# First tile of a chunked scan: seven source levels scaled on VectorE straight from SBUF, two on GpSimd

### What is the reference?

```python
# H = 32 heads of HEAD_DIM 8, R = 2, chunks of 128 rows, L0_attn_x is (1, 2048, 128)
xg = (lam * dt)[..., None, None] * xh
xb = ((1.0 - lam) * dt * alpha)[..., None, None] * x_prev
cum = jnp.cumsum(ch(log_dA), axis=2)
dmat = exp(where(mask, cum[l] - cum[m], NEG))          # decay from row m to row l, per head
sg = einsum('bclgn,bcmgrn->bclmgr', Cc, Bgc) * SCALE
sb = einsum('bclgn,bcmgrn->bclmgr', Cc, Bbc) * SCALE
y_intra = einsum(sg, dg, xgc) + einsum(sb, dg, xbc)
st = einsum(dec_end, Bgc, xgc) + einsum(dec_end, Bbc, xbc)
_, Sprev = jax.lax.scan(step, zeros, (cdec, st))       # state from chunk to chunk
y_inter = SCALE * einsum('bclgn,bclge,bcgenp->bclgep', Cc, dec_in, Sprev)
y = _rms((y_intra + y_inter) * silu(z)) @ W_out
```

### What does the change do?

For tile 0 alone, VectorE scales the seven levels 8 down to 2 (`first_scaled`), reading the scales from `source_scale` in SBUF, and GpSimd scales levels 0 and 1. ScalarE's first copy of scales to PSUM is gone, and its copy for tile 1 no longer waits for VectorE's scaling of tile 0. All other tiles are split as before.

```diff
+FIRST_BY_DVE = 7
...
         # ScalarE
-            def first_scales():
-                nc.scalar.activation(scale_bank, p.es[:, LEV + 2 - BY_DVE:LEV + 2, 0, :], ACT.Copy).then_inc(S("first_scales_out"), 1)
-
             def scales_out(c):
-                if c == 0:
-                    p.after(a, "b_scaled_dve", 0)
...
-            first_scales()
             turned(0)
...
         # VectorE
+            def first_scaled():
+                for level in range(FIRST_BY_DVE):
+                    ins = scale(nc.vector, 0, 0, LEV + 1 - level, p.es[:, LEV + 1 - level, 0, :])
+                ins.then_inc(S("b_scaled_dve"), 1)
+
             def scaled(c, k):
-                if c:
-                    p.after(v, "b_scales_out", c - 1)
-                else:
-                    v.wait_ge(S("first_scales_out"), 1)
+                p.after(v, "b_scales_out", c - 1)
...
-            scaled(0, 0)
+            first_scaled()
             masked(0, 0)
...
         # GpSimd
-            def sources(c, k):
+            def sources(c, k, n=LEV + 2 - BY_DVE):
                 p.after(g, "b_terms", c - 2)
-                for level in range(LEV + 2 - BY_DVE):
+                for level in range(n):
                     ins = scale(nc.gpsimd, c, k, level, p.es[:, level, c, :])
...
-            sources(0, 0)
+            sources(0, 0, LEV + 2 - FIRST_BY_DVE)
```

### What did one profiled run look like?

How to read it: one execution, slowest core, us unless ns; L and a number is a source line. 1 busy time by engine, 2 the same in 40 slices (tenths; PEclk the granted TensorE clock), 3 DMA queues, 4 the chain that set the end, 5 groups by cost and what they waited for, 6 DMA issues and landing times. The chain is left out here.

```text
span 639.0 us, 8313 instructions
## 1 busy us (share of the span) xinstructions
PE 516.6 (81%) x2607; PEld 416.0 (65%) x2607; DVE 399.3 (62%) x967; ACT 239.2 (37%) x565; POOL 269.1 (42%) x275
## 2 busy tenths in 40 slices
PE   3976719999999999577899999978799887398840
PEld 2643317888878787355688887846589776397740
DVE  4548986898989987675443626178912535555427
ACT  2773711122122332335423344452057547054423
POOL 0005642878778787256233353230002001367733
PEclk9997858999999999768999999978969895599985
DMA  7000010000000000040000000060000002111222
GB/s 254 2 1 0 0 42 1 2 0 1 1 1 1 1 0 1 26 139 2 0 2 0 0 0 0 1 270 2 0 1 2 0 11 74 34 43 55 51 81 80
DMA packets 17431, 18.86 MB, mean 30 GB/s; under 512 B 4240, under 2 KB 14608, under 8 KB 17008
## 3 DMA queue, kind: packets, MB, share of 16 engines
q1 hardware_dynamic: 15920, 15.36, 7.2%
q0 software_dynamic: 1472, 3.02, 1.8%
HBM read 14.77 MB, written 3.60 MB: 29 GB/s over the span
## 5 line engine op out<-in xcount | busy, mean ns | idle before, releaser
L824 PE MATMUL terms_psum<-x_scaled,scores 128*128 128x256 f32 x512 | 115.6, 379 | 1.2 <-DVE terms L916 1.2
L824 PEld LDWEIGHTS terms_psum<-x_scaled,scores 128*128 128x128 f32 x512 | 95.1, 191 | 13.1 <-issue 1.4
L690 POOL TENSOR_TENSOR x_scaled<-x_heads,source_scale 128x512 f32<-128x512 f32 x64 | 66.7, 1074 | 8.3 <-PEq L145 8.3
L272 POOL TENSOR_TENSOR x_res<-x_res,layer_out 128x128 f32<-128x128 f32 x48 | 22.8, 504 | 105.0 <-ACT layer_out L265 104.8
L1072 PE MATMUL hidden_psum<-hidden_high,mlp_weights_high 128*128 128x512 f32 x128 | 51.8, 405 | 7.7 <-ACT gelu_out L1143 3.6
L1072 PE MATMUL hidden_psum<-hidden_low,mlp_weights_high 128*128 128x512 f32 x128 | 50.5, 394 | 0.0
L1072 PE MATMUL hidden_psum<-hidden_high,mlp_weights_low 128*128 128x512 f32 x128 | 50.4, 394 | 0.0
L690 DVE TENSOR_TENSOR x_scaled<-x_heads,scale_psum 128x512 f32<-128x512 f32 x80 | 49.0, 677 | 0.0
L889 DVE TENSOR_TENSOR terms<-terms_psum,target_scale 128x768 f32<-128x768 f32 (+1 forms) x32 | 34.7, 1085 | 18.7 <-PE terms_psum L829 18.7
L681 POOL TENSOR_TENSOR terms<-terms 128x768 f32<-128x768 f32 x15 | 27.2, 1815 | 39.7 <-DVE terms L889 39.7
L1889 ACT ACTIVATE expert_hidden<-slot_up_psum,slot_vecs 128x128 f32<-128x128 f32 x92 | 26.2, 367 | 45.5 <-PE slot_up_psum L1848 45.5
(11 more groups left out here) (297 smaller groups left out, 1197.8 us busy)
## 6 DMA issues: line engine op xcount, KB each, us to landing
expert_w<-in_ew1T SPq DMA_DIRECT2D x1, 2048.0 KB, 7.6
expert_w<-in_ew2T SPq DMA_DIRECT2D x1, 2048.0 KB, 12.0
x_res<-in_L_attn_x SPq DMA_DIRECT2D x4, 256.0 KB, 3.5
level_mask<-in_level_masks SPq DMA_DIRECT2D x1, 1024.0 KB, 10.5
mlp_late_weights<-in_h1T SPq DMA_DIRECT2D x1, 1024.0 KB, 5.1
mlp_late_weights<-in_h2T SPq DMA_DIRECT2D x1, 1024.0 KB, 9.0
rows<-payload SPq DMA_DIRECT2D x2, 512.0 KB, 3.2
layer_out<-routed SPq DMA_DIRECT2D x4, 256.0 KB, 3.7
```

The source lines that it names most:

```text
L272: self.nc.gpsimd.tensor_tensor(self.x[:, c, :], self.x[:, c, :], self.ao[:, c, :], ALU.add).then_inc(self.sem("x_added"), 1)
L690: return engine.tensor_tensor(heads(xs[:, k, level, :]), heads(p.xb[:, c, :]), e, ALU.mult)
L824: nc.tensor.matmul(p_terms[:, l, :], gm[:, k, j, r, :], xs[:, k, j, r * DI:(r + 1) * DI], start=(n == 0), stop=(n == len(parts) - 1))
```

### How long did it take before?

| what | value |
|---|---|
| median time | 640.78 us |
| profiled execution: its own time, its span | 640.78 us, 639.0 us |
| mean granted TensorE clock | 0.897 |
| TensorE busy, whole span | 516.6 us (81%) |
| VectorE, ScalarE, GpSimd busy | 399.3, 239.2, 269.1 us |
| stretch 86.00 to 100.60 us (start of the scan), 14.60 us | TensorE 6.30, VectorE 9.31, GpSimd 8.29 us busy, clock 0.50 |
| stretch 100.60 to 113.00 us, 12.40 us | TensorE 12.40, VectorE 10.12, GpSimd 1.82 us busy, clock 0.99 |
| stretch 113.00 to 250.00 us (the scan), 137.00 us | TensorE 136.53, VectorE 122.23, GpSimd 108.92 us busy, clock 1.00 |

### What did the forecast say?

The scan's start was taken to bound, as TensorE, nearly always busy from 113 to 250 us, cannot catch up. 90.71 + 10.08 + 0.69 = 101.5 us, 7.2 us later; 640.8 + 7.2 = 648.0 us, range 644.6 to 650.0 us.

### Did it help?

Change in run time: +0.62%.

The changed kernel takes 646.43 us (median of 6 runs, 643.94 to 647.08), the kernel before 642.56 us (6 runs, 639.86 to 643.55; the 640.78 us given above was the median of 3 of them). The ratio is 1.0062, with a 95% interval of 1.0036 to 1.0089: slower by 4.0 us, or 2.3 to 5.7 us. The medians themselves lie 3.9 us apart. The profiled execution took 646.58 us, with a span of 644.7 us.

What follows compares the result with a forecast made beforehand.

Steps and rivals of the forecast that it cites:

- The wait for ScalarE's copy of the scales: Start of the scan: removing ScalarE's copy to PSUM is worth almost nothing; VectorE begins at 91.25 us right behind its memset.
- Two more levels on VectorE: Tile 0, start of scan: two more scalings cost VectorE 1.4 us if it goes ahead and GpSimd yields.
- The engines take turns, six times: Start of scan: VectorE's SBUF scalings alternate with GpSimd's two of tile 0 and four of tile 1, from 90.71 us.
- A turn lasts 1.68 us: Each VectorE and GpSimd pair at the scan's start repeats every about 1.68 us; six make 10.08 us.
- VectorE ends 7.2 us later, and so does all of the scan: VectorE's scalings end at 101.5 us against 94.25 us; masks, scores and all of the scan move with them.
- All of it reaches the end: Whole kernel: the 7.2 us delay at the scan's start adds fully to the total, 640.8 to 648.0 us.
- The rival: Start of scan: VectorE pays only 1.4 us, GpSimd's later wait absorbs its side; about 642.2 us, within 0.5%, chance 0.12.

### Why was the prediction right on the direction, the cause and the range, and 3.2 us too high on the loss?

The main cause: while GpSimd multiplies from SBUF, a VectorE product with both inputs in SBUF takes turns with it. Each pair of instructions then takes about 1.48 us, where VectorE alone needs 0.60 to 0.68 us. The seven first scalings took 9.07 us from SBUF and 4.20 us with only their scales moved back to PSUM. Run beside each other, the changed kernel took 646.24 us, the one with the scales back in PSUM 643.56 us, and the kernel before the change 642.28 us. Everything behind the scalings shifted, as TensorE is busy for 136.53 of 137.00 us in the rest of the scan.

The total of 648.0 us missed the measured 646.43 us by only 1.6 us, and that is in part luck. The forecast loss was 7.2 us and the measured one 4.0 us, 3.2 us less. But the forecast stood on 640.8 us for the kernel before, which further runs put at 642.56 us, and the two errors offset each other. On its own base, a loss of 4.0 us would have given 644.8 us, just inside the range of 644.6 to 650.0 us. Of the 3.2 us, 1.2 us are the size of a turn, 0.4 us the idle time ahead of the masks, both shown below, and 1.7 us stay open (the parts are rounded).

- *The wait for ScalarE's copy of the scales is worth nothing.* Right. VectorE started 0.20 us behind the start of its memset with the copy and 0.20 us without it.
- *Two more levels on VectorE would by themselves cost 1.4 us; the two fewer on GpSimd give nothing.* Right in kind. With seven levels from PSUM, where the engines do not collide, VectorE took 4.20 us against 3.00 for five, so 1.2 us, and the masks came only 0.8 us later. Before the change VectorE had stood idle for 0.31 us ahead of the masks, waiting for the first scores; its longer work filled that. That kernel took 643.56 us, ratio 1.0014 (0.9984 to 1.0045), no measurable loss. GpSimd, the engine relieved, waited 17.77 us for its next work in the changed kernel.
- *The engines take turns, six times, as GpSimd goes on to tile 1 at once.* Right. With GpSimd held back until VectorE was through, most of VectorE's scalings took 0.68 us again, all seven 5.57 us, and the kernel 642.94 us, ratio 1.0017 (0.9996 to 1.0037). With only the scales' place changed and five levels as before, it took 645.42 us, ratio 1.0044 (1.0023 to 1.0066).
- *A turn lasts 1.68 us.* Here the sum was off. That figure came from another product of 512 columns, which takes GpSimd 1.27 us by itself; the scaling takes it 1.07 us. GpSimd's scalings started 1.48 us apart in the changed kernel (90.9 to 96.8 us in four steps), so six turns took 1.2 us less than predicted, and the whole ran 9.61 us from GpSimd's start to the end of VectorE's last scaling, not the predicted 10.8 us. GpSimd's two products by themselves, in the trace of the kernel before (the second row in ns: least, median, most):

```profile
68.86 1.27 POOL L521 TENSOR_TENSOR rotation<-proj_rest,d_sin 128x512 f32<-128x512 f32 x1 [5.58 <-DVE proj_rest L517]
```

```profile
L690 POOL TENSOR_TENSOR x_scaled<-x_heads,source_scale x64: 1063/1072/1084, 90.7 to 249.9; 128x512 f32<-128x512 f32 x64
```

- *VectorE ends 7.2 us later, and so does all of the scan.* Counted from the memset, VectorE ended its scalings 6.07 us later (9.27 us against 3.20), by the smaller turn. The masks came only 5.69 us later (9.20 us against 3.51), as the step leaves out the 0.31 us for which VectorE had waited ahead of them. The first terms came 15.39 us behind the memset, in two traces of the changed kernel, instead of 9.72 or 9.73 us, in three of the one before: 5.67 us later.
- *All of it reaches the end.* Open. The total rose by 4.0 us, interval 2.3 to 5.7 us, which just reaches 5.67 us. The places where a part might return are TensorE's rise to its full clock in the first terms (7.1 to 8.7 us for the same 32 matmuls, in one and the same kernel) and the layers behind the scan (376.2 and 380.3 us in two traces of the changed kernel, 379.5, 381.4 and 380.4 us in three of the kernel before). They scatter by as much as the missing 1.7 us. The spans of the first trace of each, 639.0 and 644.7 us, do lie 5.7 us apart, but that execution of the kernel before, at 640.78 us, was faster than its median of 642.56 us, so the pair doesn't settle it.
- *The rival: VectorE goes ahead and GpSimd yields, 642.2 us.* Wrong. Both engines' instructions grew, VectorE's to 1.56 us and GpSimd's to 1.52 us.

The Trainium skill, "SBUF — State Buffer", section "Who interferes with whom", states that a VectorE instruction with two SBUF inputs contends with a GpSimd instruction that reads SBUF, and that one with at most one SBUF input does not, outside the two-port modes. The traces agree on both: 1.56 us a product with the scale in SBUF, 0.62 to 0.67 us with it in PSUM, GpSimd running beside it in both.

The same page of the Trainium skill, section "SBUF: two separate sides", calls the shared port pair an exclusive lock for the whole instruction. The traces agree only in part: the engines do take turns, but GpSimd's 1.07 us and VectorE's 0.68 us would add up to 1.75 us a turn, and a turn took 1.48 us. Recorded durations overlap a little from one instruction to the next on one engine. Yet the spacing of starts, 1.04 us on GpSimd and 0.60 us on VectorE, adds up to 1.64 us, still more than was measured. The measurement decides.

### What carries over to other kernels?

A copy of a small operand to PSUM can look like a needless step, and yet be what keeps VectorE off the path of GpSimd. Before dropping it, count the SBUF inputs of each VectorE instruction and look at what GpSimd does in that stretch, the work of the next tile included. If the copy must go, let GpSimd wait where it has slack: held back here, it still finished tile 1 12.2 us before TensorE read it. Neither remedy made this kernel faster than it was before the change (643.56 us with the scales back in PSUM, 642.94 us with GpSimd held back, 642.28 us before), as the copy had cost nothing to begin with. And take the price of a collision from the very instruction that will collide, with GpSimd's own duration in it. Check the base too: with three runs the median of the kernel before stood 1.8 us below that of six.

### What did the runs show of the hardware that was not expected?

- The turn is shorter than the sum of the two instructions: 1.48 us against 1.07 + 0.68 us for the scalings, in two kernels (with VectorE at seven and at five levels, median GpSimd duration 1.516 us in both). The recorded 1.56 and 1.52 us add up to 3.08 us in a turn of 1.48 us, so each contains a wait for the other engine. The two rows overlap and their sum isn't time.
- The granted clock of TensorE rises from 0.50 (1.2 GHz) to 1.00 (2.4 GHz) at another moment in each execution, against the same instructions. In three traces of the kernel before, TensorE set in again 6.1 us behind the memset and stayed busy, and the same 32 matmuls behind the same 9.72 us took 7.11, 8.66 and 7.29 us. From 102 to 103 us, which is 10.7 to 12.6 us behind the memset, the clock was 1.00, 0.50 and 1.00. A single pair of traces therefore can't price anything under 1.6 us that lies across such a rise.
